# Who rounds the rotated K: from VectorE to GpSimd and ScalarE in an attention and FFN kernel

**Trace summary.** How to read it: one execution, slowest core, us unless ns; L and a number is a source line. 1 busy time by engine, 2 the same in 40 slices (tenths; PEclk the granted TensorE clock), 3 DMA queues, 4 the chain that set the end, 5 groups by cost and what they waited for, 6 DMA issues and landing times. The chain is left out here.

```text
span 946.9 us, 13023 instructions
## 1 busy us (share of the span) xinstructions
PE 821.4 (87%) x4779; PEld 531.6 (56%) x4779; DVE 709.9 (75%) x879; ACT 484.6 (51%) x688; POOL 590.9 (62%) x349
## 2 busy tenths in 40 slices
PE   6799898999999889999998899999897969972088
PEld 4555555666656555665554566556453548751088
DVE  6867767867787698587678777888897275699975
ACT  5254465644446465445565545444354534798650
POOL 3578886777869577777886577779697600161300
PEclk9999999999999999999999899999997979995589
DMA  8110000002000000100000002000010000000002
GB/s 269 49 42 12 13 11 12 12 12 67 4 21 12 12 12 12 56 12 12 13 15 9 12 12 89 1 23 5 20 34 1 1 1 1 0 1 0 0 23 68
DMA packets 19406, 23.20 MB, mean 24 GB/s; under 512 B 3600, under 2 KB 13968, under 8 KB 19344
## 3 DMA queue, kind: packets, MB, share of 16 engines
q1 hardware_dynamic: 18112, 22.29, 8.0%
q10 hardware_dynamic: 1232, 0.07, 0.1%
HBM read 11.87 MB, written 2.10 MB: 15 GB/s over the span
## 5 line engine op out<-in xcount | busy, mean ns | idle before, releaser
L753 DVE TENSOR_REDUCE mx<-ring 128x2 f32<-128x1024 f32 x192 | 229.5, 1222 | 109.0 <-PE ring L457 108.1
L925 POOL TENSOR_TENSOR acc<-acc,prob 128x1024 f32<-128x1024 f32 x96 | 230.1, 2397 | 22.1 <-ACT prob L577 9.6
L577 ACT ACTIVATE prob<-ring 128x1024 f32<-128x1024 f32 x128 | 127.7, 1025 | 130.6 <-PE ring L478 130.3
L925 POOL TENSOR_TENSOR acc<-acc,xs 128x1024 f32<-128x1024 f32 x47 | 112.4, 2391 | 9.0 <-ACT xs L577 4.2
L478 PE MATMUL ring<-qh,kh 64*128 64x512 f32 x384 | 91.9, 473 | 12.8 <-DVE mx L753 8.7
L909 POOL TENSOR_TENSOR kcos<-kcos,rot 128x512 f32<-128x512 f32 x32 | 43.3, 1354 | 86.1 <-DVE kh L745 86.1
L457 PE MATMUL ring<-kh,qh 64*128 64x512 f32 x384 | 79.6, 433 | 18.1 <-DVE kh L745 16.7
L478 PEld LDWEIGHTS ring<-qh,kh 64*128 64x128 f32 x384 | 37.0, 188 | 83.0 <-issue 39.7
L478 PE MATMUL ring<-ql,kh 64*128 64x512 f32 x384 | 77.7, 398 | 0.0
L478 PE MATMUL ring<-qh,kl 64*128 64x512 f32 x384 | 77.6, 398 | 0.0
L577 ACT ACTIVATE xs<-ring 128x1024 f32<-128x1024 f32 x64 | 63.6, 1021 | 26.3 <-PE ring L478 26.3
(11 more groups left out here) (253 smaller groups left out, 1990.4 us busy)
## 6 DMA issues: line engine op xcount, KB each, us to landing
rot<-early SPq DMA_DIRECT2D x128, 64.0 KB, 2.0
toks<-in_ctx SPq DMA_DIRECT2D x8, 512.0 KB, 5.0
out<-xs SPq DMA_DIRECT2D x8, 256.0 KB, 2.1
xs<-in_x SPq DMA_DIRECT2D x1, 1536.0 KB, 14.6
vals<-in_L_xattn_Wkv SPq DMA_DIRECT2D x2, 512.0 KB, 9.7
toks<-in_L_ffn_w_gate SPq DMA_DIRECT2D x1, 768.0 KB, 5.1
toks<-in_L_ffn_w_up SPq DMA_DIRECT2D x1, 768.0 KB, 8.2
cs<-in_L_ffn_w_down SPq DMA_DIRECT2D x1, 768.0 KB, 4.2
```

The costliest lines, as they stand in the source:

```text
L577: nc.scalar.activation(prob[t % NP], ring[TURN["T", n, kt] % 3][:, :], ACT.Exp).then_inc(exp_done, 1)
L753: dve.tensor_reduce(mx[:, :, qt, c], M[:, :].rearrange("p (h k) -> p h k", h=2), AX.X, ALU.max).then_inc(max_done, 1)
L925: pool.tensor_tensor(acc[:, :], acc[:, :], prob[t % NP], ALU.add).then_inc(add_done, KT - end if kt == end else 1)
```

**Starting point.**

| what | value |
|---|---|
| time, median of 3 runs | 943.3 us (941.39 to 945.1) |
| the profiled execution, its own time | 948.82 us |
| its span, first to last instruction | 946.9 us |
| TensorE (PE) busy | 821.4 us, 87% |
| VectorE (DVE) busy | 709.9 us, 75% |
| GpSimd (POOL) busy | 590.9 us, 62% |
| ScalarE (ACT) busy | 484.6 us, 51% |
| 320 to 440 us: PE, DVE, ACT, POOL busy | 112.86, 91.60, 60.30, 88.26 us |
| mean granted TensorE clock | 0.945 of full speed |

**Computes.**

```python
# x: (4, 512, 256), ctx: (4, 1024, 256); 8 heads of 64; cos and sin by position
def xattn(ctx, lat):                       # lat = layernorm(x)
    xn, ln = layer_norm(ctx), layer_norm(lat)
    q = ln @ Wq * 64 ** -0.5
    k_x, v_x = split(xn @ Wkv)
    k_l, v_l = split(ln @ Wkv)
    neg_half = concatenate([-k_x[..., 32:], k_x[..., :32]], -1)
    k_x = k_x * cos + neg_half * sin       # rotated keys, 1024 of the 1536
    k, v = concatenate([k_x, k_l]), concatenate([v_x, v_l])
    return (softmax(q @ k.T) @ v) @ Wo     # per head
x = x + xattn(ctx, layernorm(x))
x = x + ffn(layernorm(x))
```

**Patch.** GpSimd adds `kcos` and `rot` right behind its sine product, once VectorE's cosine product is there, instead of behind VectorE's own addition. ScalarE copies that sum into `kh`, which rounds it to the upper part. In the main loop this copy stands behind the first exponential of the next group; ahead of the loop it stands where VectorE's addition stood. VectorE's addition is gone. GpSimd still takes the lower part from the sum and `kh`, and so waits for ScalarE's copy.

```diff
--- before.py
+++ after.py
@@ -567,6 +567,10 @@
                     _, i, j = k
                     nc.scalar.activation(weight_part(0, i, j), src[:, 0:384], ACT.Copy).then_inc(fw_hi, 1)
 
+            def turned(n, i):
+                wait(act, k_full[i], n + 1)
+                nc.scalar.activation(kh[n % 2][:, i * NQ:(i + 1) * NQ], kcos[i], ACT.Copy).then_inc(k_hi[i], 1)
+
             def weigh(n, kt):
                 t = KT * n + kt
                 wait(act, t_ready, t + 1)
@@ -647,17 +651,24 @@
                     split_w(2)
                 if k == ("MAX", 0, 2):
                     split_w(3)
-                if k[0] not in ("MAX", "TURN") and k != ("V", 0, 0, 4):
+                if k[0] == "TURN":
+                    turned(k[1], k[2])
+                elif k[0] != "MAX" and k != ("V", 0, 0, 4):
                     job(k)
                 if k == ("MAX", 0, 11):
                     job(("V", 0, 0, 4))
                     descend(0)
             for i in range(4):
                 wait(act, w_lo[i], 1)
+            halves = []
             for n in range(STEPS):
                 for g in range(GROUPS):
                     for i in range(GT):
                         weigh(n, GT * g + i)
+                        if i == 0:
+                            for k in halves:
+                                turned(k[1], k[2])
+                    halves = [k for k in phase_jobs(n, g) if k[0] == "K" and k[2] < 2]
                     for i, k in enumerate(phase_jobs(n, g)):
                         job(k)
                         if g == 2 and i == 0 and n + 1 < STEPS:
@@ -739,11 +750,6 @@
                     wait(dve, fw_hi, 4 * i + j + 1)
                     dve.tensor_tensor(weight_part(1, i, j), src[:, 0:384], weight_part(0, i, j).bitcast(F32), ALU.subtract).then_inc(done, 1)
 
-            def turned(n, i):
-                wait(dve, sin_done[i], n + 1)
-                wait_done(dve, ("K", n, i))
-                dve.tensor_tensor(kh[n % 2][:, i * NQ:(i + 1) * NQ], kcos[i], rot[i], ALU.add).then_inc(k_hi[i], 1)
-
             def maximum(n, u):
                 c, qt = keys_of(n, u), u % QT
                 M = ring[TURN["MAX", n, u] % 3]
@@ -830,9 +836,7 @@
                     wait(dve, gb_in[0], 32)
                 if k[0] == "MAX":
                     maximum(k[1], k[2])
-                elif k[0] == "TURN":
-                    turned(k[1], k[2])
-                elif k != ("Q", 0):
+                elif k[0] != "TURN" and k != ("Q", 0):
                     job(k)
                 if k == ("K", 0, 0):
                     job(("Q", 0))
@@ -856,9 +860,6 @@
                         round_weights(W_ROUND[n, g])
                     if (n, g) in TOKEN_STATS:
                         token_stats(TOKEN_STATS[n, g])
-                    for k in jobs:
-                        if k[0] == "K" and k[2] < 2:
-                            turned(k[1], k[2])
                     if g == 0 and n:
                         low_out(n - 1)
             norm_halves()
@@ -905,9 +906,10 @@
                 wait(pool, rot_done[i], 64 * (n + 1))
                 pool.tensor_tensor(rot[i], rot[i], sin_s[:, i * NQ:(i + 1) * NQ], ALU.mult).then_inc(sin_done[i], 1)
                 hi, lo = (t[n % 2][:, i * NQ:(i + 1) * NQ] for t in (kh, kl))
+                wait(pool, sin_done[i], n + 1)
+                wait_done(pool, ("K", n, i))
+                pool.tensor_tensor(kcos[i], kcos[i], rot[i], ALU.add).then_inc(k_full[i], 1)
                 wait(pool, k_hi[i], n + 1)
-                pool.tensor_tensor(kcos[i], kcos[i], rot[i], ALU.add).then_inc(k_full[i], 1)
-                wait(pool, k_full[i], n + 1)
                 pool.tensor_tensor(lo, kcos[i], hi.bitcast(F32), ALU.subtract).then_inc(k_lo[i], 1)
 
             def add(n, kt):
```

**Effect.** Slower: a run takes 2.1% more time than it did.

The changed kernel takes 961.97 us (median of 4 runs, 959.62 to 963.55) against 942.35 us before (4 runs, 938.0 to 945.1): the ratio is 1.0211, 95% interval 1.0165 to 1.0256. The change made the kernel slower, by about 19.6 us. The profiled execution's span is 959.9 us, 13.0 us more than before; the profiled execution of the kernel before (948.82 us) was 6.5 us above its median, so lengths taken from the two profiles understate the loss. VectorE's busy time fell from 709.9 to 672.8 us, ScalarE's rose from 484.6 to 501.2 us, and the granted TensorE clock stayed (mean 0.950, before 0.945).

The account below looks back on a forecast made before the run. TensorE was taken to bound the attention stage. Losses of 21 x 1.0 + 8 x 0.3 = 23.4 us, less 3 to 4 absorbed, gave about +20 us: 963 us, range 951 to 972.

Parts of the forecast that it names:

- The claim that GpSimd's sum would be in time: Group at 400 us: GpSimd's sum, 1.29 us, is ready for the copy; sine product ends 414.47, first exponential starts 417.01.
- The size of the copy: The added ScalarE copy, behind the group's first exponential, takes about 0.6 us, sized by the like copy L588 of 0.63 us.
- The loss per half, 1.0 us in an ordinary group: Main loop: maxima wait for the copy, so the third score tile starts 1.0 us later; counted for 21 of 29 halves.
- The discount for eight cheap halves: Eight halves like that at 505 us lose about 0.3 us each; the reduction already waits for a stretched lower-part subtraction.
- GpSimd's order, put at nothing: GpSimd's waits for VectorE's addition, 86.1 us in all, go away, but end last nowhere here.
- the forecast's 23.4 us for all halves: Main loop's 29 turned halves: 21 x 1.0 + 8 x 0.3 = 23.4 us lost, before absorption.
- The forecast's 3 to 4 us absorbed at later waits: Of the 23.4 us summed loss, 3 to 4 us are absorbed at later waits, leaving about +20 us.
- The rival of a faster kernel: The maxima's 12 waits, 16.7 us, vanish, Wo products come forward, the copy hides in ring waits: 936 us; faster 0.07.

**Why the forecast of a slower kernel was right, and which terms were off.**

The forecast was 963 us, slower by about 20 us; measured were 961.97 us and 19.6 us.

**The main cause.** In the changed kernel, the copy that makes K's upper part stands behind a group's first exponential in ScalarE's program, and the maxima that need it stand ahead of the third score tile in TensorE's. So TensorE, which bounds the attention, waits for the copy in nearly every group that reads a newly turned half: 31 waits, 42.5 us, in place of 12 waits, 16.7 us, for VectorE's addition. With the copy ahead of the exponential and nothing else changed the kernel took 948.94 us, 13.0 us less. With the copy behind the second exponential it took 998.11 us, 36.1 us more. With GpSimd's new order alone and the copy on VectorE it took 938.06 us, no slower than before. So 13.0 us of the loss are the copy's place behind the exponential. A further 10.9 us, between 938.06 and 948.94, come with the copy on ScalarE even ahead of it.

The profiles show where the time went in a step (one batch and pair of heads, in three groups, 0 to 2, of four score tiles). A group is measured on TensorE, from the first product of its first score tile to that of the next group. A half turned in group 2 is read in group 0 of the next step, a half turned in group 0 in group 1. The table gives the difference to the kernel before, in us, worked out from the traces; each row is one profiled execution.

| kernel | groups 0 of steps 1 to 13 | groups 1 | groups 2 | group 1 of steps 4, 8 | group 1 of steps 3, 7, 11 | group 2 of step 6 |
|---|---|---|---|---|---|---|
| changed | +14.9 | +13.4 | -14.7 | +0.81, +0.82 | +1.33, +1.31, +1.33 | -2.58 |
| GpSimd's new order, copy on VectorE | 0.0 | +6.7 | -13.9 | 0.00, +0.01 | +0.70, +0.71, +0.71 | -2.61 |
| copy ahead of the exponential | 0.0 | +14.4 | -15.5 | 0.00, -0.03 | +0.99, +1.01, +0.99 | -2.58 |
| ahead only for halves read in group 1 | +15.0 | +7.2 | -15.2 | 0.00, -0.02 | +1.00, +0.99, +1.01 | -2.61 |
| copy behind the second exponential | +28.6 | +34.8 | -14.3 | +1.75, +1.73 | clock fell | -2.61 |

The single groups named had the full clock in both kernels; the sums also hold groups in which it fell.

**The claim that GpSimd's sum would be in time: held.** ScalarE waited for it once, 2.9 us, since a sum that ends at 431.05 meets an exponential that starts at 431.93 anyway.

**The size of the copy: held.** It was taken as 0.6 us from a like copy of 0.63 us; it took 0.62 us (median of 32). The Trainium skill, "ScalarE: Activation LUTs", section "What ACT_TABLE_LOAD costs", gives an ACTIVATE with immediate scale and bias 186 ns + 0.833 ns per element of a partition. Estimated from that page, 512 elements take 612 ns; the trace, with 622 ns, agrees.

**The loss per half, 1.0 us in an ordinary group: right in kind, slightly small.** In one steady group the third score tile moved by 1.05 us, and the fourth, which waits for the reduction, by 1.22 us. Each of the thirteen groups 0 became 1.04 to 1.26 us longer, and this loss was gone in every one of them with the copy ahead of the exponential.

**The discount for eight cheap halves: this term failed.** It said that eight halves read in group 1 would lose only 0.3 us, since VectorE's reduction there already waited behind a subtraction stretched to 1.81 us. Where the clock was full they lost 0.8 us in steps 4 and 8 and 1.3 us in steps 3, 7 and 11. In steps 4 and 8 the stretched subtraction had held nothing back. VectorE's timeline of the kernel before, step 8: the subtraction ends at 417.53, and the reduction then waits for TensorE.

```profile
415.71 1.82 DVE L777 TENSOR_TENSOR ol<-osum,oh 128x512 fp32r<-128x512 f32 x1
418.16 1.23 DVE L753 TENSOR_REDUCE mx<-ring 128x2 f32<-128x1024 f32 x1 [0.63 <-PE ring L457]
```

In steps 3, 7 and 11, 0.7 of the 1.3 us are also lost with GpSimd's new order alone and the copy on VectorE; the 0.6 us left are still twice the discounted loss. The half of step 9, counted in full at 1.0 us, lost 0.8 us, as those of steps 4 and 8.

**GpSimd's order, put at nothing: this failed too, in both directions.** The forecast held that GpSimd's waits for the addition, 86.1 us, end last nowhere, and gave their going no price. But GpSimd's sum now runs earlier and meets other work of VectorE. Where it costs, step 7 shows. The kernel before: VectorE normalises the attention output (L773) while GpSimd is idle.

```profile
371.06 0.69 DVE L773 TENSOR_TENSOR osum<-osum,rinv 128x512 f32<-128x512 f32 x1
372.44 1.29 POOL L909 TENSOR_TENSOR kcos<-kcos,rot 128x512 f32<-128x512 f32 x1 [1.60 <-DVE kh L745]
```

The changed kernel: the same product (L779) runs beside the sum and takes 1.68 us. ScalarE's rounding of its result (L592) stands ahead of the first exponential and the copy.

```profile
383.28 1.28 POOL L911 TENSOR_TENSOR kcos<-kcos,rot 128x512 f32<-128x512 f32 x1
383.43 1.68 DVE L779 TENSOR_TENSOR osum<-osum,rinv 128x512 f32<-128x512 f32 x1
385.14 0.63 ACT L592 ACTIVATE oh<-osum 128x512 fp32r<-128x512 f32 x1 [4.30 <-DVE osum L779]
385.68 1.00 ACT L581 ACTIVATE xs<-ring 128x1024 f32<-128x1024 f32 x1
386.58 0.62 ACT L572 ACTIVATE kh<-kcos 128x512 fp32r<-128x512 f32 x1
```

Where it gains is group 2: the changed kernel's groups 2 are 14.7 us shorter together, and about as much in each of the other four kernels, which all have the new order. The gain lies in steps 5, 6, 9, 10, 12 and 13.

**Luck in the sum.** In the profiled executions the groups 0 and 1 of steps 1 to 13 lost 28.3 us, more than the forecast's 23.4 us for all halves, and the groups 2 won back 14.7 us. The forecast's 3 to 4 us absorbed at later waits rested on no row. So a discount too large, a cost and a gain left out, and an allowance without a source nearly cancelled; that 963 us came so close to 961.97 us is in good part luck.

**Where the missed gain lies, in the two largest cases.** In step 10 VectorE takes three lower parts of a layer norm (L711 before, L722 now) while GpSimd adds probabilities. VectorE's timeline of the kernel before:

```profile
514.31 2.62 DVE L711 TENSOR_TENSOR wgl<-lnf,wgh 128x512 fp32r<-128x512 f32 x1 [0.22 <-ACT lnf L546]
516.86 2.88 DVE L711 TENSOR_TENSOR wgl<-fb,wgh 128x512 fp32r<-128x512 f32 x1
519.65 2.86 DVE L711 TENSOR_TENSOR wgl<-lnf,wgh 128x512 fp32r<-128x512 f32 x1
522.44 2.34 DVE L753 TENSOR_REDUCE mx<-ring 128x2 f32<-128x1024 f32 x2
```

TensorE's fourth score tile of group 2 waits for that reduction; its lines of the kernel before in step 6 and in step 10:

```profile
346.69 0.50 PE L478 MATMUL ring<-qh,kh 64*128 64x512 f32 x2 [2.77 <-DVE mx L753]
...
523.71 0.80 PE L478 MATMUL ring<-qh,kh 64*128 64x512 f32 x2 [2.78 <-DVE mx L753]
```

GpSimd's timeline of the kernel before, in the same stretch:

```profile
514.01 5.17 POOL L925 TENSOR_TENSOR acc<-acc,prob 128x1024 f32<-128x1024 f32 x2
519.52 5.20 POOL L925 TENSOR_TENSOR acc<-acc,prob 128x1024 f32<-128x1024 f32 x2 [0.34 <-ACT prob L577]
```

And VectorE's of the changed kernel, where GpSimd's adds end at 536.36 and the next starts at 539.90:

```profile
534.67 2.25 DVE L722 TENSOR_TENSOR wgl<-lnf,wgh 128x512 fp32r<-128x512 f32 x1 [0.74 <-ACT lnf L546]
536.84 0.68 DVE L722 TENSOR_TENSOR wgl<-fb,wgh 128x512 fp32r<-128x512 f32 x1
537.76 0.69 DVE L722 TENSOR_TENSOR wgl<-lnf,wgh 128x512 fp32r<-128x512 f32 x1 [0.24 <-ACT lnf L546]
```

The same subtraction takes 0.68 us while GpSimd is idle and up to 2.88 us beside its adds. The three took 8.36 us in steps 6 and 10 before, and 4.05 and 3.62 us after. TensorE's waits of 2.77 and 2.78 us are gone in the changed kernel, and group 2 of step 6 is 2.58 us shorter. In step 10 it is 5.28 us shorter, but not by the collision alone: in the kernel before the clock fell there as well (0.83 from 517.2 to 537.1 us, against 1.00 in group 2 of step 6). With GpSimd's new order alone the three took 3.50 us in step 10 (0.69, 2.13 and 0.68) and the step 45.11 us in place of 50.94. So the gain comes with GpSimd's order. That the collision is what makes the groups shorter is read from these traces; no run isolated it. The gains in steps 5, 9, 12 and 13 were not followed to a cause.

**The rival of a faster kernel**, 936 us by shorter queues and hidden copies: the run with GpSimd's order alone came out at 938.06 us, so a part of that effect may exist (its interval just includes no change). The copy behind the exponential outweighs it.

**What stays open.** With the copy ahead of the exponential the kernel is still 0.8% slower than before (interval 0.4% to 1.2%). In its profile the groups 0 lose nothing; what is lost lies in the groups 1, +14.4 us. ScalarE waits 16 times, 17.3 us, for GpSimd's sum over the whole span. In groups that normalise tokens the copy starts behind 2.06 us of that work and pushes the exponential back. VectorE's normalising product, stretched in step 7 of the changed kernel, is stretched here in steps 5 and 9 too, from 0.69 to about 1.7 us. And the clock fell in several of these groups. How the rest splits between these was not isolated.

**What to carry to other kernels.**

Moving work to an idle engine moves it into that engine's program order, and the place there can cost more than the work: 0.62 us of copy cost 0.8 to 1.2 us of TensorE's time per half in the groups that nothing else disturbed, since it also waited for an exponential that its result did not need. For a result that the bounding engine is about to read, compare the end of the operation ahead of it in the new queue with the time when the reader wants it. An estimate for one steady group is not the sum over a schedule; steps with other work beside them can gain or lose several us, so check a few of each kind. An operation that now runs earlier on one engine can collide with new neighbours and free old ones. And a total that comes out right says little about its terms: compare them group by group.

**What the runs showed of the hardware that had not been expected.**

A VectorE subtraction of two SBUF operands (128 x 512, float32) took 0.68 us alone and 2.6 to 2.9 us beside GpSimd's adds of two SBUF operands, which take 2.4 us each where they meet nothing and 2.6 us there. Beside GpSimd's sum of 1.28 us, VectorE's product of the same size took 1.68 us in place of 0.69. One collision with an add of 128 x 1024 costs VectorE about 2.2 us, more than three times the operation. The Trainium skill, "SBUF — State Buffer", section "Who interferes with whom", states that a VectorE instruction with two SBUF inputs contends with a GpSimd instruction that reads SBUF; these rows agree. VectorE's reductions of PSUM took 1.22 us on average in both kernels, with GpSimd busy 62% and 61% of the span.

One fall of the clock cost about as much here as the copy's place did in one group. Group 1 of steps 5 and 9 does the same work. In the changed kernel it took 15.81 us at a mean granted clock of 0.89 (step 5) and 14.68 us at full clock (step 9), 1.1 us apart; with GpSimd's new order alone it was step 9 that fell to 0.89, with 15.91 us against 14.82. In step 10 of the changed kernel the clock fell to the lower level (1.2 GHz) near the end of a wait of 3.74 us for the copy, in the kernel before near the end of the wait of 2.78 us; the like wait of 2.77 us in step 6 had no fall behind it.
